# Eight small products of ones between the heads' products and the next row's score products, in two late slots of an attention and expert kernel

## The chip, the cores and the metric

The kernel runs on one core of one Trainium2 chip. The metric is the device time of one execution in microseconds; less is better.

## What is computed

The reference is one attention layer and one expert layer over `x` of 8 rows by 256 tokens by 256 features:

```python
x = x + layernorm(attn(layernorm(x)))     # 16 heads of 16 features, low-rank q and kv, rope
x = x + layernorm(ffn(layernorm(x)))      # shared expert + top-1 of 8 routed experts
```

In the attention, for each of the 8 batch rows (here "rows" 0 to 7):

```python
scores = jnp.einsum('bqhd,bkhd->bhqk', q, k) / np.sqrt(hd)
probs = jax.nn.softmax(scores, axis=-1)
a = jnp.einsum('bhqk,bkhd->bqhd', probs, v)
```

## The kernel before

All engines run programs written out by hand, with semaphores between them. The attention goes through eight slots, one for each row, and a slot has 16 heads. In the slot of row `b`, `run_slot` calls for each head `h`, in this order: `head(b, par, h)`, then the score products of the next row (`SM`, `sm_scores`) with the number `u = h`, then the steps that `order` names for this head, and at every fourth head a group of 16 products of probabilities and values (`quad`, L1603). The last slot (row 7) has no next row; there `play` puts in steps of the output of row 6, and the first products of the experts.

What TensorE does in these functions:

- `head` (L1623) makes the scores of one head of the row at hand, as a pair of products with 256 columns, which ScalarE turns into exponentials (L884). They come out of split operands (99 partitions), in which three rows hold the maximum to be subtracted.
- `sm_scores` (L1564) makes the scores of two heads of the next row, again as a pair of products, only so that VectorE can take their maxima (L1098). It has two banks in turn, so number `u` waits until the maximum of number `u - 2` has been taken: `pe.wait_ge(sm["sm_max"], ... NH * b + u - 1)`.
- `quad` (L1603) waits for four exponentials and adds up probabilities times values.
- Behind the last heads, other engines work on the row before: VectorE's addition, statistics and normalisation (L1118, L1002, L1128), GpSimd's power (L644) and addition (L684), VectorE's second normalisation (L1145), which TensorE turns (`d_xn2T`, by L1430).
- In the slot of row 7, the output of row 6 goes on: ScalarE copies the summed products out (`o_copy`, L877), TensorE turns them (`av_turn`, L1430), VectorE divides (L1105, L1109).

`ones_on(n)` makes `n` products of a 128 by 128 tile of ones with itself, in bf16, into bank 7 (`w2`), which nobody reads. Before, it is called at the beginning only: `W_ones` (66 of them) and `W_few` (8 of them).

Bank 5 (`w0`) holds, row by row, the keys before their bias. ScalarE copies them out in two halves (`qk_copy`, L830), and each copy adds one to the semaphore `k_sb`; row 7 is worked on two slots ahead, in the slot of row 5. After that, bank 5 is next written in the slot of row 7.

Of the kernel before, what the change touches and what calls it, by code (L numbers as in the profile page):

```python
# [29 lines left out]
P = 128  # L30
B, S, D = 8, 256, 256
NH, HD = 16, 16
# [84 lines left out]
def program(nc, x, const, w_down, w_q, w_kv, w_rope, w_out, w_router, bias_col, bias_v, bias_o,  # L117
# [6 lines left out]
    with ExitStack() as ctx:  # L124
        def sb(name, shape, dt=F32):
            return ctx.enter_context(nc.sbuf_tensor(name, shape, dt))

        def sem(name):
            return ctx.enter_context(nc.semaphore(name))
# [60 lines left out]
        ones_bf = sb("ones_bf", [P, P], BF16)  # L190
# [72 lines left out]
        st_bank, sm_bank, av_bank, w0, w1, w2 = bank[0:2], bank[2:4], bank[4], bank[5], bank[6], bank[7]  # L263
# [6 lines left out]
        def two(t):  # L270
            return t[:, :].rearrange("p (a c) -> p a c", a=2)
# [37 lines left out]
        sm = {n: sem(n) for n in names}  # L309

        def counted(value):

            return not isinstance(value, int) or value > 0
# [35 lines left out]
        def place(h):  # L349

            return 2 * (h % HT) + h // HT
# [64 lines left out]
        def nothing(*_):  # L416
            return None
# [1003 lines left out]
        def _(pe):  # L1421
# [10 lines left out]
            def warm_bf(b, par):  # L1432

                pe.wait_ge(sm["setup_dve"], 1)
                ones_on(WARM_ONES)

            def ones_on(n):
                for _ in range(n):
                    pe.matmul(w2[:, 0:P], ones_bf[:, :], ones_bf[:, :], start=True, stop=True)  # L1439

            def a_xnT(b, par):
                pe.wait_ge(sm["xn_ready"], TB * (b + 1))
# [166 lines left out]
            def head(b, par, h):  # L1609
                if h == 0 and isinstance(b, int) and b < 2:  # L1610
                    pe.wait_ge(sm["ones_rows"], 32)
                if b == 0 and h < 2:
                    pe.wait_ge(*((sm["hk_sb"], 4), (sm["v_ready"], 1))[h])
                if b == 0 and h == 0:
                    pe.wait_ge(sm["stacked0"], 16 * 2 * NSLOT)
                if h == 0:
                    pe.wait_ge(sm["m_rows0"], 16 * (b + 1))
                if h == 8:
                    pe.wait_ge(sm["m_rows1"], 16 * (b + 1))
                if counted(NH * b + h - 1):  # L1620
                    pe.wait_ge(sm["exp_done"], NH * b + h - 1)
                for k in range(TB):
                    last = pe.matmul(two(st_bank[h % 2])[:, k, :],  # L1623
                                     stacks[0:MROWS, par, 1, place(h), P * k:P * k + P],
                                     stacks[0:MROWS, par, 0, place(h), :], start=True, stop=True)
                last.then_inc(sm["st_ready"], 1)

            def behind(b, par, h):
                if h % QUAD < QUAD - 1:
                    return  # L1630
                if h >= QUAD:
                    quad(b, par, h // QUAD - 1)
                elif exists(b - 1):
                    quad(b - 1, 1 - par, NQ - 1)
# [50 lines left out]
            def d_router(b, par):  # L1685
                pe.wait_ge(sm["xn2T_sb"], b + 1)
                for t in range(TB):
                    last = products(router_bank(b)[:, E * t:E * t + E], [(xn2T[:, k, P * t:P * t + P], wr_sb[:, k, :])
                                                             for k in range(KT)])
                last.then_inc(sm["rt_ps"], 1)  # L1690

            steps = {"W_ones": warm_bf, "W_few": lambda b, par: ones_on(8), "H_Q": first_qk_a, "H_QK": first_qk_b,
                     "B_xnT": a_xnT, "B_turn": a_xnT, "F_turn": first_turn, "B_ct": a_ct, "B_ct1": lambda b, par: ct_half(b, 1), "A_R": a_rope, "A_Q": a_q,
                     "A_QK": a_qk, "N_v": a_v,
# [159 lines left out]
            def first_routed(s, p):  # L1854
# [10 lines left out]
                    7: "D_wo:6", 8: "K:0", 9: "PV1:7 Ga:0", 10: "Gb:0", 11: "Ua:0", 12: "Ub:0", 13: "PV2:7"}  # L1865

            run_attention(pe, head, steps, order, last, behind)
            play(steps, "PV3:7 E_xn2T:6 D_avT0:7 E_router:6 D_avT1:7 G:1 D_aT:7 D_wo:7 U:1 Y:0 G:2 U:2 Y:1"
                        " E_xn2T:7 G:3 E_router:7 U:3 K:1 Y:2 G:4 U:4 Y:3 G:5 U:5 Y:4"
# [87 lines left out]
```

## Time and profile before

| | us |
|---|---|
| median of 3 runs | 426.26 |
| the three runs | 424.71 to 427.06 |
| the profiled execution, its own time | 424.66 |
| its span, first to last instruction | 422.8 |

| engine | busy us | share of the span |
|---|---|---|
| TensorE (PE) products | 399.0 | 94% |
| TensorE weight loads (PEld) | 300.2 | 71% |
| VectorE (DVE) | 272.9 | 65% |
| ScalarE (ACT) | 207.3 | 49% |
| GpSimd (POOL) | 130.6 | 31% |

The profile shows one execution. All times are counted from the first instruction of the span. A product's time runs from its start to its modelled end, and products overlap, so a busy TensorE isn't one at its peak. The mean granted clock of TensorE over the span is 0.992, where 1 is full speed.

### The profile page before, as it was taken

How to read it: one execution, taken by the hardware profiler on the slowest of the kernel's cores; microseconds unless marked ns; L12 is line 12 of the kernel's file. 1: busy time of each engine (PE TensorE's matmuls, PEld its weight loads, DVE VectorE, ACT ScalarE, POOL GpSimd, SP SyncE). 2: the span in 40 equal slices, each digit the busy share in tenths (PEclk: the TensorE clock that was granted, in tenths of full speed). 3: DMA queues.
4: the chain of work that ended last, by engine and by line, in shares of the span. 5: the costliest groups of instructions: out<-in, count | busy, mean ns of one | idle time of the engine just before them, and what ended most of it. 6: DMA issues, size and time to landing. Idle time of an engine off the chain costs nothing.

```text
span 422.8 us, 9481 instructions
## 1 busy us (share of the span) xinstructions
PE 399.0 (94%) x3411; PEld 300.2 (71%) x3411; DVE 272.9 (65%) x632; ACT 207.3 (49%) x381; POOL 130.6 (31%) x185
## 2 busy tenths in 40 slices
PE   8998999999999999797989999999999999999991
PEld 8765557676767776463768999999994444588991
DVE  5665677978878777865675694222226898725876
ACT  1745748585776667545551213344447767311110
POOL 2424515344251615303402002221112220026873
PEclk9999999999999999998999999999999999999998
DMA  7845235373635546450147750011111111124342
GB/s 251 212 119 150 58 94 184 91 225 95 220 85 163 150 111 193 102 175 12 43 144 229 224 177 26 27 50 51 52 50 51 40 47 32 51 59 123 106 127 74
DMA packets 50772, 47.29 MB, mean 112 GB/s; under 512 B 5350, under 2 KB 45542, under 8 KB 50726
## 3 DMA queue, kind: packets, MB, share of 16 engines
q1 hardware_dynamic: 44795, 38.31, 30.8%
q0 software_dynamic: 1632, 4.46, 3.8%
q10 hardware_dynamic: 4299, 3.92, 2.8%
q8 instruction: 28, 0.46, 0.5%
q14 instruction: 18, 0.15, 0.1%
HBM read 25.19 MB, written 8.65 MB: 80 GB/s over the span
## 4 chain that ended last, share of the span: by engine, by line
PE 73%; DVE 13%; issue 4%; POOL 3%; ACT 3%; DMA 2%; another core or an unknown queue 1%; DVEq 0%; ACTq 0%; POOLq 0%
PE bank L1426 32%; PE bank L1754 7%; PE bank L1430 6%; PE bank L1603 6%; PE bank L1623 6%; PE bank L1564 5%; PE bank L1779 3%; DVE nmax L1098 2%; PE bank L1502 2%; PE bank L1439 2%; PE bank L1550 2%; PE bank L1492 1%; DVE wall L1128 1%; DVE stacks L1396 1%; DVE stats_at L1002 1%
## 5 line engine op out<-in xcount | busy, mean ns | idle before, releaser
L1098 DVE TENSOR_REDUCE nmax<-bank 128x2 f32<-128x512 f32 x112 | 74.2, 686 | 27.3 <-PE bank L1564 26.7
L1426 PE MATMUL bank<-stacks,wall 128*128 128x128 f32 x512 | 61.9, 276 | 0.9 <-ACT stacks L920 0.4
L1426 PEld LDWEIGHTS bank<-stacks,wall 128*128 128x128 f32 x512 | 60.0, 192 | 3.5 <-issue 2.4
L1304 DVE TENSOR_TENSOR stacks<-stacks,bank 128x512 f32<-128x512 f32 x34 | 23.3, 686 | 51.9 <-PE bank L1426 47.3
L884 ACT ACTIVATE pv<-bank 128x512 f32<-128x512 f32 x64 | 38.3, 603 | 35.2 <-PE bank L1623 34.3
L920 ACT ACTIVATE stacks<-bank 128x512 f32<-128x512 f32 x34 | 20.3, 597 | 65.3 <-PE bank L1426 38.9
L884 ACT ACTIVATE wall<-bank 128x512 f32<-128x512 f32 x64 | 38.3, 606 | 25.2 <-PE bank L1623 25.1
L1623 PE MATMUL bank<-stacks 99*128 99x256 bf16 x256 | 49.2, 276 | 1.4 <-ACT wall L884 0.9
L1426 PE MATMUL bank<-wall,stacks 128*128 128x256 f32 (+1 forms) x208 | 49.5, 381 | 0.8 <-DVE stacks L1304 0.8
L1564 PE MATMUL bank<-stacks 96*128 96x256 bf16 x224 | 42.3, 273 | 6.6 <-DVE nmax L1098 6.5
L716 POOL DMA_INDIRECT stacks<-x_sc,row_i x18 | 20.3, 1126 | 89.2 <-PE bank L1430 70.1
L1426 PEld LDWEIGHTS bank<-wall,stacks 128*128 128x128 f32 x208 | 37.5, 190 | 5.3 <-DVE stacks L1304 1.2
L1623 PEld LDWEIGHTS bank<-stacks 99*128 99x128 bf16 x256 | 21.6, 100 | 23.5 <-issue 12.4
L1426 PEld LDWEIGHTS bank<-stacks,pv 128*128 128x128 f32 x320 | 37.2, 192 | 1.2 <-ACT stacks L914 0.7
L1426 PE MATMUL bank<-stacks,pv 128*128 128x128 f32 x320 | 37.4, 275 | 0.5 <-ACT stacks L914 0.5
L1754 PE MATMUL bank<-wall,stacks 128*32 x64 | 30.1, 595 | 0.5 <-ACT wdo_sb L933 0.5
L1564 PEld LDWEIGHTS bank<-stacks 96*128 96x128 bf16 x224 | 20.3, 97 | 13.9 <-DVE nmax L1098 11.3
L656 POOL TENSOR_TENSOR wall<-wall,low_sb 128x512 f32<-128x512 f32 x14 | 16.1, 1159 | 38.2 <-ACT low_sb L850 38.2
L731 POOL DMA_INDIRECT pv<-y_exp,back_i x16 | 16.0, 1001 | 33.8 <-DMA y_exp<-stacks 29.7
L1430 PE MATMUL bank<-cst,wall 128*128 128x128 f32 x160 | 24.0, 276 | 1.1 <-ACT wall L877 0.5
L1430 PEld LDWEIGHTS bank<-cst,wall 128*128 128x128 f32 x160 | 17.8, 140 | 4.7 <-issue 1.5
L1312 DVE COPY pv<-wall 128x1024 f32 x24 | 16.7, 695 | 4.3 <-PE bank L1779 1.7
(213 smaller groups left out, 798.4 us busy)
## 6 DMA issues: line engine op xcount, KB each, us to landing
stacks<-low_sb SPq DMA_DIRECT2D x144, 64.0 KB, 2.0
wall<-gate_up SPq DMA_DIRECT2D x8, 1024.0 KB, 5.4
wall<-down SPq DMA_DIRECT2D x8, 512.0 KB, 6.7
y_exp<-stacks ACTq DMA_DIRECT2D x18, 128.0 KB, 1.7
x_tok<-wall SPq DMA_DIRECT2D x8, 256.0 KB, 2.5
stacks<-x_tok SPq DMA_DIRECT2D x16, 128.0 KB
out<-stacks SPq DMA_DIRECT2D x8, 256.0 KB
stacks<-low_sb SPq DMA_DIRECT2D x12, 128.0 KB, 2.4
```

What stands on the lines that cost most here:

```text
L716: pool.indirect_dma_start(out=xl[:, par, :], out_offset=None, in_=x_sc, in_offset=bass.IndirectOffsetOnAxis(ap=row_i[:, s - R0:s - R0 + 1] ...
L884: act.activation(probs[h // QUAD % 2][:, h % QUAD, :], st_bank[h % 2][:, :], ACT.Exp, scale=SCALE).then_inc(sm["exp_done"], 1)
L920: act.activation(sg, fg[:, :], ACT.Silu).then_inc(sm["sg_sb"], 1)
L1098: dve.tensor_reduce(nmax[:, half, qt, 2 * pair:2 * pair + 2], two(sm_bank[u % 2]), AX.X, ALU.max, negate=True).then_inc(sm["sm_max"], 1)
L1304: dve.tensor_tensor(to, sg, fu[:, :], ALU.mult).then_inc(sm["h_sb"], 1)
L1312: dve.tensor_copy(to, of).then_inc(sm[("gate_dve", "up_dve", "down_dve")[side]], 1)
L1426: last = pe.matmul(out_ap, lhsT, rhs, start=(n == 0), stop=(n == len(pairs) - 1))
L1430: return pe.transpose(out_ap, in_ap, ident)
L1564: last = pe.matmul(two(sm_bank[u % 2])[:, c, :], stacks[0:ROWS, par, 0, place(h), P * qt:P * qt + P], stacks[0:ROWS, par, 1, place(h), :], ...
L1603: last = pe.matmul(two(av_bank)[32 * c:32 * c + 32, g % 2, :], v_aug[:, par, k, QUAD * g + c, :], probs[g % 2][:, c, S * k:S * k + S], sta ...
L1623: last = pe.matmul(two(st_bank[h % 2])[:, k, :], stacks[0:MROWS, par, 1, place(h), P * k:P * k + P], stacks[0:MROWS, par, 0, place(h), :], ...
L1754: last = pe.matmul((fg, fu)[r][U * n:U * n + U, :], xT[:, p, P * k + U * n:P * k + U * n + U], w, start=(k == 0), stop=(k == KT - 1))
```

## The change

`ones_on` takes the bank as an argument. In the slots of rows 5 and 6 (`B - 3`, `B - 2`), behind the pair of products of heads 14 and 15, TensorE waits until all sixteen copies of keys have been made and then makes eight products of ones into bank 5. They stand ahead of the next row's score products of the same number. Nobody reads what they write. Nothing else is touched.

```diff
-            def ones_on(n):
+            def ones_on(n, to=w2):
                 for _ in range(n):
-                    pe.matmul(w2[:, 0:P], ones_bf[:, :], ones_bf[:, :], start=True, stop=True)
+                    pe.matmul(to[:, 0:P], ones_bf[:, :], ones_bf[:, :], start=True, stop=True)
...
                 last.then_inc(sm["st_ready"], 1)
+                if b in (B - 3, B - 2) and h >= NH - 2:
+
+                    pe.wait_ge(sm["k_sb"], 2 * B)
+                    ones_on(8, w0)
```

## Rows read from the trace of the kernel before

**Rows 1.** The page: busy tenths and granted clock in 40 equal slices.

```profile
PEld 8765557676767776463768999999994444588991
...
PEclk9999999999999999998999999999999999999998
```

**Rows 2.** Windows: length, busy us (instructions) by engine, granted clock, DMA share, GB/s.

```profile
190.50:191.00 0.50, 0.00 (x0) 0.00 (x0) 0.50 (x1) 0.41 (x2) 0.48 (x1) 1.00 0.00 0
...
194.00:194.50 0.50, 0.50 (x5) 0.13 (x2) 0.35 (x2) 0.00 (x0) 0.00 (x0) 0.50 0.00 0
...
197.50:198.00 0.50, 0.50 (x7) 0.45 (x5) 0.00 (x0) 0.38 (x1) 0.00 (x0) 1.00 0.00 0
```

**Rows 3.** Timeline, end of slot 6: start, us, instruction, count, idle before and releaser.

```profile
189.87 0.38 PE L1623 MATMUL bank<-stacks 99*128 99x256 bf16 x2
...
191.09 0.39 PE L1564 MATMUL bank<-stacks 96*128 96x256 bf16 x2 [0.84 <-DVE nmax L1098]
...
191.32 0.38 PE L1623 MATMUL bank<-stacks 99*128 99x256 bf16 x2
...
192.80 0.39 PE L1564 MATMUL bank<-stacks 96*128 96x256 bf16 x2 [1.10 <-DVE nmax L1098]
...
193.12 1.29 PE L1603 MATMUL bank<-pv 128*32 128x256 f32 x16
...
194.35 1.04 PE L1623 MATMUL bank<-stacks 99*128 99x256 bf16 x4
...
195.31 1.94 PE L1603 MATMUL bank<-wall,pv 128*32 128x256 f32 x16
...
197.18 0.40 PE L1623 MATMUL bank<-stacks 99*128 99x256 bf16 x2
...
197.42 0.60 PE L1430 MATMUL bank<-cst,wall 128*128 128x128 f32 x4
```

**Rows 4.** Timeline, end of slot 5.

```profile
168.37 0.38 PE L1623 MATMUL bank<-stacks 99*128 99x256 bf16 x2
...
169.59 0.39 PE L1564 MATMUL bank<-stacks 96*128 96x256 bf16 x2 [0.84 <-DVE nmax L1098]
...
169.82 0.38 PE L1623 MATMUL bank<-stacks 99*128 99x256 bf16 x2
...
171.29 0.39 PE L1564 MATMUL bank<-stacks 96*128 96x256 bf16 x2 [1.09 <-DVE nmax L1098]
...
171.61 1.07 PE L1603 MATMUL bank<-pv 128*32 128x256 f32 x16
```

**Rows 5.** The chain of waits that ended last: start, us, what.

```profile
195.38 1.86 PE bank L1603 x16
...
198.12 0.60 ACT wall L877
...
198.76 0.67 PE bank L1430 x4
```

**Rows 6.** Window of the experts' part, columns as in rows 2.

```profile
260.00:300.00 40.00, 39.53 (x302) 37.80 (x301) 10.41 (x15) 16.17 (x28) 7.86 (x7) 1.00 0.14 43
```

**Rows 7.** Timeline of ScalarE: the last copy of keys.

```profile
159.17 0.52 ACT L830 ACTIVATE wall<-bank,bcol 128x256 f32<-128x256 f32 x1
```

**Rows 8.** Timeline of TensorE at the beginning: products of ones.

```profile
1.04 6.25 PE L1439 MATMUL bank<-ones_bf 128*128 128x128 bf16 x66 [1.04 <-DVE units_of L995]
...
7.57 0.61 PE L1439 MATMUL bank<-ones_bf 128*128 128x128 bf16 x8
```

**Rows 9.** Timeline of TensorE in slot 7: products of two heads.

```profile
213.48 0.61 PE L1623 MATMUL bank<-stacks 99*128 99x256 bf16 x4
```

**Rows 10.** Timeline of VectorE in slot 7: the second normalisation of row 5.

```profile
195.69 0.88 DVE L1145 SCALAR_TENSOR_TENSOR wall<-x_sb,mv,rstd 128x256 f32<-128x256 f32 x2 [0.23 <-POOL rstd L644]
```

**Rows 11.** Timeline of TensorE at the beginning of slot 6.

```profile
174.01 0.39 PE L1564 MATMUL bank<-stacks 96*128 96x256 bf16 x2 [0.56 <-DVE nmax L1098]
...
175.21 0.28 PE L1584 MATMUL bank<-idb,mparts 128*24 128x128 bf16 x2 [0.21 <-POOL mparts L678]
```

## The prediction

> **What bounds the kernel now.** I read the page's slices first. TensorE is busy in 94% of the span, its row of tenths stands at 9 nearly everywhere from the middle on, and its clock row shows a single 8 ahead of the end [rows 1]. So two things matter to an edit that gives TensorE more products: whether they land in a place where it is idle, and what happens at that 8.
>
> The windows of half a microsecond show what the 8 is. From 190.5 to 191.0 TensorE does nothing, at a granted clock of 1.00; at 194.0 the clock is 0.50, and from 197.5 it is 1.00 again [rows 2]. 0.50 is the 1.2 GHz level, 1.00 the 2.4 GHz one. Ahead of the fall stand two idle times close together; ahead of the rise stands unbroken work [rows 3].
>
> The timeline says why it was thin. This is the end of slot 6, the slot of row 6: the products of heads 14 and 15 (L1623) run at 189.87 and 191.32, and each is followed by the next row's pair of score products (L1564), which wait 0.84 and 1.10 us for VectorE's maxima [rows 3]. The end of slot 5 has the same order and nearly the same waits, 0.84 and 1.09 us [rows 4], and there the page shows no loss of clock. So the same pattern cost the clock once out of twice.
>
> The chain of waits that ended last goes through the slow stretch: the group of 16 at 195.38 stands in it with 1.86 us, and soon after it ScalarE's copy at 198.12 and the transposes at 198.76 that wait for it [rows 5]. So what the low clock cost stood on the path. Further on the path is TensorE's own work: between 260 and 300 us it is busy for 39.53 of 40.00 [rows 6]. A start that comes earlier is kept there.
>
> **The change, part by part.** It adds, in the slots of rows 5 and 6 after the products of heads 14 and 15, a wait on the copied keys and eight products of ones: 4 places, 32 products, 32 weight loads. Nothing is removed or moved, no DMA is added, no other engine gets an instruction.
>
> *The wait.* It wants all sixteen key copies. The last of them is ScalarE's line 830 for row 7, which ends at 159.17 + 0.52 = 159.69 [rows 7]; the first place that asks is at 168.37. It has been met for 8.7 us, and I cost it at nothing. Behind it are the score products of the next row, which wait for something later anyway.
>
> *The products.* Eight products of the same form took 0.61 us from the first start to the last end [rows 8]. Put each eight behind the end of the head's products, with no overlap allowed: 168.37 + 0.38 + 0.61 = 169.36 against a start at 169.59; 169.82 + 0.38 + 0.61 = 170.81 against 171.29; 189.87 + 0.38 + 0.61 = 190.86 against 191.09; 191.32 + 0.38 + 0.61 = 192.31 against 192.80 [rows 3, 4]. All four end ahead of the maximum that releases the next product, by 0.23, 0.48, 0.23 and 0.49 us. The cover is VectorE's work on the maxima and the normalisation, which the change does not touch. Cost 0. The slowest stretch of such products, the kernel's first 66, took 6.25 us [rows 8], 95 ns each and 0.76 for eight: still under each idle time. If the cover were gone, 4 x 0.61 = 2.44 us would stand on the path; that is the upper bound.
>
> *The clock.* TensorE would no longer stand empty between 190.25 and 191.09 and between 191.70 and 192.80: 2 x 0.61 = 1.22 us of products go into 1.94 us of idle time. If that keeps the clock at 1.00 through the stretch that was slow, three groups shrink to what the same work takes at 1.00:
> - the group of 16 at 193.12, 1.29 us, against 1.07 at 171.61 in slot 5 [rows 3, 4]: 0.22;
> - four products of two heads, 1.04 us, against 0.61 at 213.48 [rows 3, 9]: 0.43;
> - the group of 16 at 195.31, 1.94 us, against 1.07 [rows 3, 4]: 0.87.
>
> Together 1.52 us. Head 2's products would then start at 197.18 - 1.52 = 195.66.
>
> What is late next? The transposes at 198.76 follow ScalarE's copy [rows 5], which in ScalarE's order follows head 2's exponential, so they would come 1.52 us earlier, at 197.24. In between TensorE has the transposes of row 5's second normalisation, at 197.42 with nothing waited for [rows 3]. Their input is VectorE's line 1145, which waited for GpSimd's power and ends at 195.69 + 0.88 = 196.57, whatever TensorE's clock [rows 10]. So they start at 196.6 and not earlier, behind head 2. Four such transposes took 0.60 us to the last end, and head 3's pair behind them 0.24 (the starts at 197.18 and 197.42 are that far apart) [rows 3]: the path's transposes then start at 196.60 + 0.60 + 0.24 = 197.44 at the latest. So the gain is 198.76 - 197.44 = 1.32 us with no overlap and 1.52 without that wait; I take 1.4. The rest of row 6's output (division, transposes, output product) hangs on these, and what follows is TensorE's own work, so I let all of it through: -1.4 us. Lower bound of the gain 0 (the clock falls anyway); upper bound below.
>
> *Slot 5.* In the profiled execution nothing was lost there, so nothing is won. An execution that lost its clock there would lose what slot 6 lost, 1.52 us of TensorE time, less the idle time that the longer work would fill: 0.56 and 0.21 us [rows 11]. That is 0.75 us, an estimate from these rows.
>
> **The sum.** The profiled execution has a span of 422.8 us and a time of 424.66. With -1.4 us it is 423.3. The median of the runs shown is 426.26, 1.6 us over the profiled one, and they spread by 2.35 us; what they lost where is not shown. Taking off the same amount: 426.26 - 1.4 = 424.9 us, -0.33%.
>
> A rule of the Trainium skill speaks against the change: the page "TensorE: Matmul & The Clock Gate", section "Why this matters for your kernels", has the clock fall for idle gaps between bursts that are longer than any here. By it the waits of 0.84 and 1.10 us would be harmless, to fill them would win nothing, and the sum would be that of the first rival below. The trace does not agree: no longer idle time stands ahead of the fall, and yet the clock fell.
>
> **The rivals.** (a) *The clock falls anyway*, because the eights are too small or because it was not for these waits that it fell. For it: TensorE still stands idle for 0.23 and 0.49 us, and slot 5 has the same waits without a fall. Against it: slot 5 shows that such a stretch is near what is enough, and the eights take 1.22 of the 1.94 us of idle time away. Time 426.3, no change. Chance 0.20.
>
> (b) *The timed executions lose more than the profiled one.* Slot 5 has the same pattern, and the median run is 1.6 us slower than the profiled one. Where both slots fell, the gain is 1.4 + 0.75 = 2.15 us: 424.1, just beyond the 0.5% (2.13 us) that is about what a measurement of this kernel can tell from no change. Against: executions may also lose in neither, or in slot 5 alone. Chance 0.25.
>
> (c) *Slower: the cover is not there.* If VectorE frees the score banks sooner than the eights end, each eight delays the score products, the maxima behind them, and row 6 or 7. It decides where the wait drops under 0.61 us. All four gone: 426.26 + 2.44 = 428.7, +0.57%. Against: the smallest margin is 0.23 us, and in slot 6 the wait rests on a sequence of VectorE and POOL that gives the same times in slot 5: from one head's products to the score products 1.22 us in both slots, then 1.47 and 1.48 [rows 3, 4]. Chance 0.05.
>
> (d) *The clock is kept but the time is given back*, at the normalised input (196.57) (the transposes behind it start at 196.6 and not at 197.42, 0.8 us, and if the path then goes by them alone, 0.8 is all there is), or at a later wait. That gives 0.8 us or less, about 425.6. Chance 0.10.
>
> **How the numbers follow.** The forecast, 424.9, has the remaining 0.40. Faster by over 0.5% holds most of (b), 0.20, and some of the forecast where the runs lie low, 0.10: 0.30. Slower holds (c) and a little of (a) by the runs' spread: 0.06. The rest, 0.64, is within 0.5%. The range goes from (b), 424.1, less some 0.7 for the spread of a median, to (a), 426.3, with 0.5: 423.4 to 426.8. It leaves out (c) and the outer spread, under 0.2.
>
> **What would show it.** In the profile after: four groups of eight, line 1439, at the ends of slots 5 and 6, with TensorE's idle time ahead of the line of the score products down from 0.8 to 1.1 us to 0.2 to 0.6 while these products start at the same time after their heads; granted clock 1.00 in all windows from 190 to 200; the group of 16 after the change of slot at 1.07 and not 1.94; the transposes of line 1430 that follow ScalarE's copy near 197.4 and not at 198.76. A fall of the clock in that stretch means (a). Score products that start behind the eights instead of behind a maximum mean (c). A full clock with these transposes near 198 means (d). The forecast is wrong as well if the clock now falls in another place, such as 197 to 200.

## The result

The changed kernel's median is 423.64 us over 8 executions (422.57 to 424.07), against 425.97 for the kernel before, run beside it (423.62 to 427.07): a ratio of 0.9950, 95% interval 0.9928 to 0.9973. Two further comparisons of the same pair, shown below, gave 0.9964 (0.9940 to 0.9987) and 0.9957 (0.9931 to 0.9982). The change makes the kernel faster, by 0.4 to 0.5%; the forecast of 0.33% lies in all three intervals, on the small side. In microseconds the first pair of medians differs by 2.33, where 1.4 were forecast. The profiled execution took 423.33 us with a span of 421.5, where before it was 424.66 and 422.8, so 1.33 us less.

One correction first: the first line of [rows 1] is TensorE's weight loads and not its products. The product row of the kernel before, the one that the prediction speaks of, is this:

```profile
PE   8998999999999999797989999999999999999991
```

The clock row of the changed kernel, tenths in 40 equal slices; the single 8 ahead of the end has gone, and only the last slice, which is the end of the program, is left under 9:

```profile
PEclk9999999999999999999999999999999999999998
```

The windows of TensorE alone, half a microsecond each: busy us (products), granted clock, DMA share, GB/s. They answer to [rows 2]: where nothing ran at 190.5 there are products, and where the clock was 0.50 it is 1.00.

```profile
190.50:191.00 0.50, 0.29 (x3) 1.00 0.00 0
194.00:194.50 0.50, 0.50 (x8) 1.00 0.00 0
197.50:198.00 0.50, 0.48 (x5) 1.00 0.00 0
```

The timeline of TensorE, end of slot 5 and then end of slot 6, answering to [rows 3, 4]:

```profile
168.00 0.38 PE L1623 MATMUL bank<-stacks 99*128 99x256 bf16 x2
168.22 0.61 PE L1439 MATMUL bank<-ones_bf 128*128 128x128 bf16 x8
169.22 0.39 PE L1564 MATMUL bank<-stacks 96*128 96x256 bf16 x2 [0.39 <-DVE nmax L1098]
...
169.67 0.61 PE L1439 MATMUL bank<-ones_bf 128*128 128x128 bf16 x8
...
189.49 0.38 PE L1623 MATMUL bank<-stacks 99*128 99x256 bf16 x2
189.71 0.61 PE L1439 MATMUL bank<-ones_bf 128*128 128x128 bf16 x8
190.71 0.39 PE L1564 MATMUL bank<-stacks 96*128 96x256 bf16 x2 [0.39 <-DVE nmax L1098]
190.94 0.38 PE L1623 MATMUL bank<-stacks 99*128 99x256 bf16 x2
191.16 0.61 PE L1439 MATMUL bank<-ones_bf 128*128 128x128 bf16 x8
192.41 0.39 PE L1564 MATMUL bank<-stacks 96*128 96x256 bf16 x2 [0.64 <-DVE nmax L1098]
192.73 1.07 PE L1603 MATMUL bank<-pv 128*32 128x256 f32 x16
193.74 0.61 PE L1623 MATMUL bank<-stacks 99*128 99x256 bf16 x4
194.28 1.07 PE L1603 MATMUL bank<-wall,pv 128*32 128x256 f32 x16
195.28 0.39 PE L1623 MATMUL bank<-stacks 99*128 99x256 bf16 x2
196.23 0.66 PE L1430 MATMUL bank<-cst,wall 128*128 128x128 f32 x4 [0.56 <-DVE wall L1145]
...
196.95 0.60 PE L1430 MATMUL bank<-cst,wall 128*128 128x128 f32 x4
```

Three things are to be seen. No idle time stands ahead of line 1439, so the added wait was met. The score products still start 1.22 and 1.47 us behind their head's products (190.71 - 189.49, 192.41 - 190.94), as before, with 0.39 and 0.64 us of idle time left. And the three groups behind them take 1.07, 0.61 and 1.07 us, where they took 1.29, 1.04 and 1.94 [rows 3].

The chain of waits that ended last shows what stands on the path now: start, us, what.

```profile
194.56 0.71 POOL rstd L644
...
195.30 0.89 DVE wall L1145 x2
...
196.23 0.66 PE bank L1430 x4
```

The group of 16 of [rows 5] is no longer in it. The chain now comes through GpSimd's power and VectorE's second normalisation of row 5, which the prediction had named as late next.

**Where the time went.** The changed execution is ahead before the first added product: by 0.35 us at 12.6 us, by 0.37 at VectorE's line 1118 for row 4 (166.87 less 166.50, the same work in both), and by 0.38 at that line for row 5 (188.38 less 188.00), between slot 5's added products and slot 6's. This offset arises in the first 13 us and is no part of the change. Taking 0.38 off:

| place | before | after | less the offset |
|---|---|---|---|
| head 2's products, L1623 | 197.18 | 195.28 | -1.52 |
| path's transposes, L1430 | 198.76 | 196.95 | -1.43 |
| VectorE's L1118 for row 6, in slot 7 | 206.12 | 204.25 | -1.49 |
| VectorE's 28th multiplication of L1304, in the experts' second part | 377.72 | 375.87 | -1.47 |
| from there to the end of the span (a length, nothing taken off) | 45.08 | 45.63 | +0.55 |

The gain goes unchanged through 170 us and is taken back in part in the last 45 us, which I call the tail. Which of this is the change, and which is chance, is what the experiments are for.

### The profile page after: what moved, and what is told of

Read it like the earlier page. It is cut to its first block, busy times and chain, and to the rows that moved or that the text cites. A ratio compares the mean times of both kernels' runs of the same rounds, so it can differ in the third digit from the quotient of the medians.

```text
span 421.5 us, 9545 instructions
## 1 busy us (share of the span) xinstructions
PE 398.0 (94%) x3443; PEld 301.2 (71%) x3443; DVE 274.7 (65%) x632; ACT 207.2 (49%) x381; POOL 130.3 (31%) x185
## 4 chain that ended last, share of the span: by engine, by line
PE 71%; DVE 13%; issue 4%; POOL 4%; DMA 3%; ACT 3%; another core or an unknown queue 1%; SPq 0%; DVEq 0%; ACTq 0%; POOLq 0%
PE bank L1426 32%; PE bank L1758 7%; PE bank L1430 6%; PE bank L1603 5%; PE bank L1623 5%; PE bank L1564 4%; PE bank L1783 3%; DVE nmax L1098 2%; PE bank L1502 2%; PE bank L1550 2%; PE bank L1492 1%; DVE stacks L1396 1%; DMA x_sb<-x 1%; DVE wall L1128 1%; DVE stats_at L1002 1%
## 5 line engine op out<-in xcount | busy, mean ns | idle before, releaser
L1304 DVE TENSOR_TENSOR stacks<-stacks,bank 128x512 f32<-128x512 f32 x34 | 23.3, 685 | 53.2 <-PE bank L1426 47.3
L1623 PE MATMUL bank<-stacks 99*128 99x256 bf16 x256 | 48.8, 274 | 1.4 <-ACT wall L884 0.9
L1623 PEld LDWEIGHTS bank<-stacks 99*128 99x128 bf16 x256 | 21.5, 100 | 22.8 <-issue 11.4
L731 POOL DMA_INDIRECT pv<-y_exp,back_i x16 | 15.9, 997 | 33.4 <-DMA y_exp<-stacks 29.4
L1430 PE MATMUL bank<-cst,wall 128*128 128x128 f32 x160 | 24.1, 277 | 1.6 <-DVE wall L1145 0.6
L1430 PEld LDWEIGHTS bank<-cst,wall 128*128 128x128 f32 x160 | 17.8, 140 | 5.3 <-issue 1.5
```

The lines of the kernel that those rows point to most:

```text
L1304: dve.tensor_tensor(to, sg, fu[:, :], ALU.mult).then_inc(sm["h_sb"], 1)
L1430: return pe.transpose(out_ap, in_ap, ident)
L1623: last = pe.matmul(two(st_bank[h % 2])[:, k, :], stacks[0:MROWS, par, 1, place(h), P * k:P * k + P], stacks[0:MROWS, par, 0, place(h), :], ...
```

## The experiments

Two numbers are read from every profile: the **length of slot 6**, from the start of VectorE's line 1118 for row 5 to that for row 6, and the **tail**, from the start of the 28th execution of line 1304 to the end of the span, good to 0.05 us. The first is named after the place that it holds: it begins a few microseconds ahead of the end of slot 6 and ends in slot 7. The length of slot 5 is taken in the same way from row 4 to row 5. "Fall" says whether the granted clock went to 0.50 behind the end of slot 6.

| run | products of ones added | fall | slot 6, us | tail, us | ratio, 95% |
|---|---|---|---|---|---|
| before | 0 | yes | 17.74 | 45.08 | |
| after | 32 | no | 16.25 | 45.63 | 0.9950 (0.9928 to 0.9973) |
| e1 before again | 0 | no | 16.26 | 48.74 | 1.0006 (0.9978 to 1.0033) |
| e2 slot 6 only | 16 | no | 16.26 | 43.63 | 0.9926 (0.9900 to 0.9952) |
| e3 slot 5 only | 16 | yes | 17.78 | 43.70 | 0.9957 (0.9921 to 0.9993) |
| e4 fours | 16 | no | 16.26 | 43.73 | 0.9929 (0.9903 to 0.9955) |
| e5 after again | 32 | no | 16.27 | 46.01 | 0.9964 (0.9940 to 0.9987) |
| e6 slot 7's idle times | 16 | yes | 17.78 | 45.12 | 0.9977 (0.9951 to 1.0004) |
| e7 heads 10 and 11 | 32 | yes | 17.74 | 48.91 | 1.0049 (1.0027 to 1.0071) |
| e8 thirty-twos | 128 | no | 17.52 | 46.08 | 1.0048 (1.0026 to 1.0070) |
| e9 after, 16 more in the tail | 48 | no | 16.26 | 45.53 | 0.9950 (0.9927 to 0.9973) |
| e10 slot 6 only again | 16 | no | 16.26 | 43.61 | 0.9915 (0.9873 to 0.9957) |
| e11 fours again | 16 | no | 16.26 | 45.41 | 0.9936 (0.9907 to 0.9965) |
| e12 after again | 32 | no | 16.25 | 45.58 | 0.9957 (0.9931 to 0.9982) |

The ratios of the first four, of e5 to e8 and of e9 to e12 were taken on three chips, "after" in a comparison of its own.

**e1, the kernel before once more**, unchanged.

> The kernel before, unchanged, for the granted clock of many executions. Theory (the clock falls at the end of slot 5 or of slot 6, in some executions in both, in some in neither): ratio to before 1.000 within 0.3%, and the executions differ in mean clock by steps of about 0.004 (the profiled fall gave 0.992 where the changed kernel has 0.995 to 0.997); the slow executions are those of low clock, by 0.75 to 1.5 us for each step. Rival (the clock has nothing to do with the spread): mean clock the same in all executions, or not in step with the time.

The ratio is 1, and this execution kept its clock at slot 6's end: the second group of 16 takes 1.07 us behind the same waits.

```profile
191.40 0.39 PE L1564 MATMUL bank<-stacks 96*128 96x256 bf16 x2 [0.84 <-DVE nmax L1098]
...
193.11 0.39 PE L1564 MATMUL bank<-stacks 96*128 96x256 bf16 x2 [1.10 <-DVE nmax L1098]
...
194.98 1.07 PE L1603 MATMUL bank<-wall,pv 128*32 128x256 f32 x16
```

It is nevertheless the third slowest of its twelve executions, 427.24 us. TensorE's windows show another fall, in the tail, behind a stretch in which TensorE had little to do:

```profile
386.00:388.00 2.00, 0.49 (x4) 1.00 0.28 80
388.00:390.00 2.00, 1.80 (x12) 0.76 0.22 66
390.00:392.00 2.00, 2.00 (x9) 0.50 0.41 139
```

So the fall at slot 6 is not certain, and the time of one execution is not read off that fall alone. Over the twelve, time goes with the mean clock in the rough but not in step: the five executions at 0.989 or less took 427.01 to 428.90 us and the seven at 0.990 or more 423.67 to 426.90, yet the lowest clock, 0.982, took 427.01 and one at 0.993 took 426.90.

**e2, slot 6 alone, and e3, slot 5 alone.**

```diff
-                if b in (B - 3, B - 2) and h >= NH - 2:
+                if b == B - 2 and h >= NH - 2:
```

In e3 the new line has `b == B - 3`.

> Eights in the slot of row 6 alone. Theory: no fall at the end of slot 6 in any execution; falls at the end of slot 5 stay, so about two thirds of the gain: 0.9970 (1.3 us less), mean clocks of 0.996 and some of 0.992. Rival (the gain is not the clock's): half of the gain, or none, with no relation to the place.

> Eights in the slot of row 5 alone. Theory: no fall at the end of slot 5; falls at the end of slot 6 stay, so a smaller part of the gain: 0.9980 (0.8 us less), and some executions with a mean clock of 0.992. If only slot 6 ever loses its clock: 1.000.

In e2 slot 6 is as short as with all 32 products. In e3 the fall is there, in the windows of TensorE and in its timeline:

```profile
194.00:198.00 4.00, 3.81 (x33) 0.72 0.00 0
```

```profile
192.64 1.80 PE L1603 MATMUL bank<-pv 128*32 128x256 f32 x16
...
195.34 1.49 PE L1603 MATMUL bank<-wall,pv 128*32 128x256 f32 x16
```

What slot 6's end gives is thus slot 6's sixteen products. Yet both gained more than expected: e2 0.74% where 0.30% was expected, and e3, whose interval reaches to 0.9993, 0.43% where 0.20% or nothing was. Both profiles have a tail of 43.6 to 43.7 us, 1.4 us less than before's. That is a difference which neither theory held.

**e4, four instead of eight in each place.**

```diff
-                    ones_on(8, w0)
+                    ones_on(4, w0)
```

> Four products instead of eight at each of the four places. Theory, if the clock's fall depends on how much work stands in the stretch: part of the gain, 0.995 to 0.999, with some executions that still fall. If any break in the idle time is enough: the whole gain, 0.995, no fall.

The idle times are 0.61 and 0.87 us, little less than without products, and the clock stays:

```profile
191.61 0.39 PE L1439 MATMUL bank<-ones_bf 128*128 128x128 bf16 x4
192.61 0.39 PE L1564 MATMUL bank<-stacks 96*128 96x256 bf16 x2 [0.61 <-DVE nmax L1098]
...
194.32 0.39 PE L1564 MATMUL bank<-stacks 96*128 96x256 bf16 x2 [0.87 <-DVE nmax L1098]
194.64 1.07 PE L1603 MATMUL bank<-pv 128*32 128x256 f32 x16
```

**e5, the change again; e6, sixteen products at places of slot 7 where the clock was never lost; e7, the change's products where there is no idle time; e8, four times as many.** The theory after the first runs: the clock at slot 6 gives 1.5 us, and something else, perhaps any added instruction, moves the tail.

> The changed kernel once more, for many executions beside the kernel before on this chip. Two theories by now. Clock theory: the change takes away the falls of the clock at the ends of slots 5 and 6, 1.48 us for one in slot 6, and nothing else, so the ratio is 0.9965 to 0.999, for not every execution of the kernel before has a fall there (one profile of two had none). Tail theory: besides, the part after 372 us (gathers, output) is shorter by about 1.5 to 2 us in most executions once TensorE's program is some instructions longer, wherever they stand: 0.992 to 0.996.

e5 gave 0.9964, with slot 6 at 16.27 us: the main finding again. The ratio lies a hair under the clock theory's range; its tail, 46.01 us, is not the short one of the tail theory. In that tail the clock fell once more (0.53 from 388 to 390 us, 0.61 from 390 to 392), behind 2 us in which TensorE was busy for 0.17: the change does not keep the clock there.

```diff
...
+            def idle_ones(b, par):
+                pe.wait_ge(sm["mT_sb"], 2 * B)
+                ones_on(8, w0)
...
-            play(steps, "PV3:7 E_xn2T:6 D_avT0:7 E_router:6 D_avT1:7 G:1 D_aT:7 D_wo:7 U:1 Y:0 G:2 U:2 Y:1"
+            play(steps, "W_idle:7 PV3:7 E_xn2T:6 D_avT0:7 E_router:6 D_avT1:7 G:1 D_aT:7 W_idle:7 D_wo:7 U:1 Y:0 G:2 U:2 Y:1"
```

> No product of ones in slots 5 and 6. Sixteen in two idle times after the attention instead: eight where TensorE waits 0.96 us for an exponential in slot 7, eight where it waits 0.69 us for the turned output of row 7. As many instructions as with one slot's eights alone, no effect on the clock in slots 5 and 6. Clock theory: 1.000 (0.998 to 1.002), falls at the ends of slots 5 and 6 stay. Tail theory: 0.994 to 0.997, with a tail of about 43.7 us after the last product of the experts' second part instead of 45 to 49.

In e6 the fall is there as in before, and the products fill idle time that cost nothing; its interval includes 1, its ratio is just under the expected 0.998, and its tail is before's (45.12). "Any added instruction shortens the tail" fell, by this one profile. The first line is TensorE's window, the two others its timeline:

```profile
194.00:198.00 4.00, 4.00 (x38) 0.57 0.00 0
```

```profile
214.58 0.61 PE L1439 MATMUL bank<-ones_bf 128*128 128x128 bf16 x8
215.70 1.07 PE L1607 MATMUL bank<-wall,pv 128*32 128x256 f32 x16 [0.51 <-ACT wall L884]
```

```diff
-                if b in (B - 3, B - 2) and h >= NH - 2:
+                if b in (B - 3, B - 2) and h in (10, 11):
```

> The same 32 products, but behind heads 10 and 11 of the same slots, where TensorE doesn't wait. Clock theory: they cost their time, 4 x 0.45 to 0.6 = 1.8 to 2.4 us on TensorE's path, less what a later idle time takes up, and the falls at the ends of the slots stay: 1.002 to 1.005. Tail theory: the same cost, less about 1.5 to 2 us at the tail: 0.998 to 1.001.

The same 32 products four heads earlier are on TensorE's own path. They stand ahead of line 1118 here, so their cost is read one row earlier: from row 3 to row 4 it is 23.81 us against 23.36 in before, and from row 4 to row 5 21.95 against 21.50. That is 0.45 us in each slot, 0.90 together and not 1.8 to 2.4, since waits behind them took up the rest; they do not keep the clock, although the last eight (188.36 + 0.61 = 188.97) end only 2.75 us ahead of the first idle time (from 191.34 + 0.38 = 191.72):

```profile
188.36 0.61 PE L1439 MATMUL bank<-ones_bf 128*128 128x128 bf16 x8
...
191.34 0.38 PE L1623 MATMUL bank<-stacks 99*128 99x256 bf16 x2
192.56 0.39 PE L1564 MATMUL bank<-stacks 96*128 96x256 bf16 x2 [0.84 <-DVE nmax L1098]
...
196.69 1.94 PE L1603 MATMUL bank<-wall,pv 128*32 128x256 f32 x16
```

The rest of this profile's loss is mainly the tail (48.91 us, with a fall of the clock to 0.50 in the window from 390 to 392, as in e1).

```diff
-                    ones_on(8, w0)
+                    ones_on(32, w0)
```

> Thirty-two products at each place instead of eight, longer than the idle time. By the rows, 32 at 0.056 us are 1.79 us from 0.22 after the start of the head's products, against 1.22 and 1.47 us until the next score products: 0.8 and 0.55 us late, in two slots 2.7 us, of which those in slot 5 may be taken up by later waits. Cover theory (eights are free because VectorE is late anyway): 2 to 2.7 us more than with eights, ratio 1.000 to 1.003, clock at 1.00. If the products were free for another reason, such as work that TensorE does beside others: 0.995 as with eights.

Now the products and not the maxima set the start of the score products; no idle time stands ahead of line 1564:

```profile
190.18 0.38 PE L1623 MATMUL bank<-stacks 99*128 99x256 bf16 x2
190.40 1.95 PE L1439 MATMUL bank<-ones_bf 128*128 128x128 bf16 x32
192.19 0.39 PE L1564 MATMUL bank<-stacks 96*128 96x256 bf16 x2
192.41 0.38 PE L1623 MATMUL bank<-stacks 99*128 99x256 bf16 x2
192.63 1.95 PE L1439 MATMUL bank<-ones_bf 128*128 128x128 bf16 x32
194.42 0.38 PE L1564 MATMUL bank<-stacks 96*128 96x256 bf16 x2
```

They start 2.01 us after their head's products in both places, 0.79 and 0.54 later than 1.22 and 1.47: 1.33 us, against 1.35 expected. Slot 6 is 1.27 longer than with eights (17.52 less 16.25), slot 5 only 0.69, later waits there taking up the rest. This is the cover of rival (c), found by going beyond it. The whole came out dearer than expected: 1.0048 and not at most 1.003, in medians 427.88 against e5's 424.90, so 2.98 us and not 2 to 2.7. The two slots of its profile, which is the fastest of its executions, hold 1.96 of that; where the others lost more is not shown.

**e9, sixteen more in the tail's idle stretch; e10 to e12, slot 6 alone, fours and the change once more**, on one chip.

```diff
-                    gate_and_up(seq + 1, 1 - p, then, turns(kinds) if kind == "Q" else nothing)
+                    gate_and_up(seq + 1, 1 - p, then, turns(kinds) if kind == "Q" else
+                                (lambda *_: ones_on(16)) if seq == B0 + 2 else nothing)
```

> The changed kernel, and sixteen more products of ones in the tail, where TensorE has made the gate products of the tile after the third shared one and waits for VectorE's line 1304 (1.1 to 2.6 us in most of the profiles so far, and the clock fell after it in three of ten). Clock theory: no fall of the clock between 380 and 400 us, which saves 1 to 1.6 us in the executions that had one, and costs up to 0.9 us where there is no wait: 0.5 us less than the changed kernel on the same chip, or the same. If this wait is no cause of that fall: the fall stays, and the time is the same or up to 0.9 us more.

> Eights in slot 6 alone, once more, beside the changed kernel on one chip. Five profiles without eights in slot 5 showed no fall there, four of five without eights in slot 6 showed one there. Clock theory: slot 6 carries the whole gain, same time as the changed kernel within 0.3%, ratio 0.9955 to 0.9985. If the 0.9926 of its first runs was its own and not the chip's or the tail's: 0.6% under the changed kernel again.

> Four at each place, once more. Clock theory: as good as eight, within 0.3% of the changed kernel, no fall in slots 5 and 6. If the 0.9929 of its first runs was its own: 0.4% under the changed kernel again.

> The changed kernel a third time, for comparison on this chip. Clock theory: ratio 0.9955 to 0.9985 (1.48 us in four executions of five), the first two gave 0.9950 and 0.9964; no fall in slots 5 and 6.

e9 gained nothing over e12 (423.84 against 423.98 us). The profiles of e9 and e12 had no fall in the tail, and the mean clock of their 24 executions, 0.994 to 0.997, is above that of every profile with a fall, so there was nothing to win; and half of the products went ahead of the idle time rather than into it:

```profile
385.41 0.88 PE L1439 MATMUL bank<-ones_bf 128*128 128x128 bf16 x8
387.39 0.61 PE L1439 MATMUL bank<-ones_bf 128*128 128x128 bf16 x8 [1.10 <-issue]
```

Whether a filled tail would keep e1's fall away is left open. e10 and e11 lay under the changed kernel again (422.37 and 422.94 us). e10, 0.38% under it, missed the 0.3% that the clock theory allowed; e11, 0.25% under, kept within it, and e12's 0.9957 is in its range. For e10 the tail, 43.61 us, is where it is; e11's profile has 45.41, like the changed kernel's, and so does not show where its other executions gained.

**The clock of the timed executions.** The results give the mean granted clock of each one. Profiles with no fall ahead of the program's end have 0.993 to 0.997, those with one 0.989 to 0.993, and e7's with two 0.983. Without products at the end of slot 6 (the kernel before as it ran beside e1 to e12, e1 itself, e3, e6 and e7), 99 of 130 executions have 0.992 or less, and 45 have 0.989 or less; with them (after, e2, e4, e5, e8 to e12) it is 20 of 90 and 1 of 90. So what the profiles show at slot 6 fits the timed executions too, though the mean doesn't say where in an execution the clock was low.

**What the tail does.** The tails of 43.6 and of 45.6 us differ mainly in one execution of an instruction that repeats: VectorE's second addition of line 1396. Its timeline with GpSimd's gather (L731) and addition (L759), first e10, then the changed kernel:

```profile
401.75 0.42 DVE L1396 TENSOR_TENSOR stacks<-bank,pv 128x256 f32<-128x256 f32 x1 [0.71 <-DMA out<-stacks]
401.92 0.95 POOL L731 DMA_INDIRECT pv<-y_exp,back_i  x1 [0.30 <-issue]
402.09 0.41 DVE L1396 TENSOR_TENSOR stacks<-stacks,pv 128x256 f32<-128x256 f32 x1
402.89 1.27 POOL L759 TENSOR_TENSOR stacks<-stacks,x_sb 128x512 f32<-128x512 f32 x1
```

```profile
401.35 0.95 POOL L731 DMA_INDIRECT pv<-y_exp,back_i  x1 [0.30 <-issue]
401.37 0.42 DVE L1396 TENSOR_TENSOR stacks<-bank,pv 128x256 f32<-128x256 f32 x1 [0.90 <-DMA out<-stacks]
401.71 2.17 DVE L1396 TENSOR_TENSOR stacks<-stacks,pv 128x256 f32<-128x256 f32 x1
402.32 1.28 POOL L759 TENSOR_TENSOR stacks<-stacks,x_sb 128x512 f32<-128x512 f32 x1
```

In e10 the addition starts 0.17 us into GpSimd's gather and is through in 0.41. In the changed kernel VectorE has waited 0.19 us longer for the store of the output; the addition starts 0.36 us into the gather and lasts until 403.88, 0.28 us past the end of GpSimd's addition at 403.60.

The 14 profiles hold 84 such second additions, both inputs in SBUF, and they part cleanly by their start. All 24 that began while GpSimd's addition ran, or up to 0.65 us ahead of it, lasted until 0.28 to 0.29 us past its end, 0.98 to 2.23 us in all; all 60 that began 0.76 us or more ahead of the next one took 0.41 to 0.42. So the start decides, and it does so earlier than the lengths would have it: the changed kernel's would have been through at 402.12 by its usual 0.41, ahead of GpSimd's addition at 402.32. Of the first additions, with one input in PSUM, 20 began in the same span and all took 0.42 to 0.43. The page "SBUF — State Buffer" of the Trainium skill, section "Who interferes with whom", has a VectorE instruction with two inputs in SBUF contend with a GpSimd instruction that reads SBUF, and one with at most one input there not. The trace agrees: 24 of 24 were held beside 0 of 20. Such a stretched addition stood in every profile, one to three times; in the four with the short tail it stood once and early, between 387 and 389 us and for 1.1. The whole difference between the two tails, 2.00 us, is the 1.76 by which this one was stretched and the 0.24 by which it began later.

## Why the prediction was right, point by point

- **The wait costs nothing: right.** No idle time ahead of line 1439 in any of the four places.
- **The eights cost nothing: right.** Their 0.61 us went under the wait for the maxima, whose length from the head's products is unchanged. I had 0.23 and 0.49 us left over; it was 0.39 and 0.64, because the eight start 0.22 us after the pair ahead of them, and I had allowed no overlap. e8 shows the price once the cover is used up.
- **The clock is kept: right, and it is these products that keep it.** Without any at slot 6's end the clock fell in 4 of 5 profiles (before, e3, e6, e7, not e1), with them in 0 of 9. e7 shows that products elsewhere in the slot don't do it, e4 and e11 that half of them do. Rival (a) is out. The rule of the Trainium skill in "TensorE: Matmul & The Clock Gate", "Why this matters for your kernels", by which the old waits would be harmless, is not enough here: in these runs no idle time longer than 1.10 us stands in the 40 us ahead of the four falls.
- **The size, 1.52 us: right.** The three groups shrank to 1.07, 0.61 and 1.07, and head 2's products came 1.52 us earlier, the offset taken off.
- **What is late next: right.** The transposes of row 5 now wait 0.56 us for line 1145, and those of the path came 1.43 us earlier, inside 1.32 to 1.52, next to the 1.4 taken. Rival (d), 0.8 us or less, is out.
- **All of it goes through: right up to 376 us, not sized behind it.** 1.47 us arrive there; the tail's own variation, 43.6 to 48.9 us over all profiles, is larger than the effect. It gave 0.55 us back in the profiled pair; among other waits there, an addition of line 1396 was held once in before (1.63 us at 408.60) and twice in the changed kernel (1.12 at 386.84, 2.17 at 401.71). The prediction took off the profiled execution's gain and had no term for any of it.
- **Slot 5 and rival (b): not borne out by the profiles, not excluded.** In six profiles without products at slot 5's end (before, e1, e2, e6, e7, e10) the clock fell there in none, and what spreads the executions at hand is the tail. The timed executions are less clear: at a mean clock of 0.992 or less, which no profile without a fall has, were 7 of 18 with products in slot 6 alone (e2, e10), and 3 of 42 with them in both slots on the same two chips (e4, e9, e11, e12). Some of the seven may have fallen in slot 5; no profile shows it.
- **The sum.** 1.49 us, the step of slot 6, is 0.35% of 426 us; if the kernel before falls 4 times in 5, it is 0.28% on average. Measured were 0.36 to 0.50%. The excess is no part of the clock at slot 6; it would have to lie in the tail or in slot 5, and the intervals are too wide to say that it is there. The first median, 423.64, is 1.3 us under the forecast of 424.9 and nearer to the 424.1 of rival (b). It lies in the range because the range made room for (b), a cause that no profile shows: that much is luck.

**What stays open.** Kernels with 16 products had tails of 43.6 to 43.7 us in four profiles out of six (not e6, e11), kernels with 0 or with 32 and more in none of eight. Slot 6 alone was the fastest of all, 0.9926 and 0.9915, though up to 376 us it is the changed kernel to a few hundredths. The meeting with GpSimd explains the 43.6 and the 45.6 us; e6's 45.1 goes with a longer wait (TensorE idle for 2.63 us from 387.08, against 1.1 to 1.2 in the four short tails), and those of e1, e5 and e7 have a fall of the clock besides. Why the number of products some 200 us earlier should decide it, the runs do not show, and one or two profiles for each kernel are thin evidence that it does. Nor do they show why e1 kept its clock at slot 6.

## What to carry to other kernels

Where a clock row shows one slice under full, look at the windows around it for idle times close together on TensorE; if another engine's work sets the end of these waits, a few products that nobody reads are free there, and four per place did as much here as eight. Put them into the idle times themselves and check the cover: in a busy place they cost time and did not keep the clock, and beyond the idle time every further product is paid. When the gain is 0.4%, compare the length of the stage that was changed, which repeats here to a few hundredths of a microsecond, and only then the whole time.

## What I had not expected

The same program with the same data kept its clock once (e1) behind the same idle times of 0.84 and 1.10 us at which it lost it in before, and where it fell, the low stretch began at different places: the first group of 16 took 1.29 us in before, 1.21 in e7 and 1.80 in e3, against 1.07 at full clock in e1. The end of slot 5, with idle times of 0.84 and 1.09 us, lost it in none of six profiles. A VectorE addition of 0.41 us took 2.17 next to GpSimd's of 1.28, though it began 0.61 us ahead of that one, so 0.2 us in the landing of a store went with 1.8 us behind it.
